# A graph-attention kernel: each gather waits for its own slot and for an expansion six items back

## The chip, the cores and the metric

The kernel runs on one core of one Trainium2 chip. The metric is the device time of the whole program in microseconds (us). Before the change the median of three runs is 797.24 us (794.15 to 797.53).

## The reference

The input is 1250 nodes with 256 float32 features and 40000 edges (src, dst), sorted by dst. Two layers follow each other, each on a layer-normalised copy of its input and added back to it:

```python
# layer 1: GATv2 attention over the edges, 4 heads of 64
xl = (x @ W_l); xr = (x @ W_r)
e = xl[src] + xr[dst]
e = where(e >= 0, e, 0.2 * e)
score = einsum('ehd,hd->eh', e, att)
alpha = softmax of score over the edges of one dst
out = segment_sum(alpha * xl[src], dst) + bias
h = elu(out) + x;  result = layernorm(h) * gamma + beta
# layer 2: mixture of 64 experts (256 -> 512 -> 256), top 2 per node
```

## The kernel before, in words

Edges are cut into items of 128 edges; every item belongs to one window of 128 destination nodes. There are 322 items, in 108 steps (also called groups) of U = 3 (the last step has one). The attention phase is a software pipeline over these steps, with one program written out for each engine.

- **GpSimd (POOL)** fetches `xl[src]`: one indirect DMA per item (`gather_group`, L141 to L146) brings 128 rows of 264 floats from the table `xl_tab` into `G[:, g % RG, ...]`, a ring of RG = 26 slots of three items. Steps 0 to 3 (AHEAD = 4) are gathered ahead of the attention phase, all others in its gpsimd block. Each gather adds 16 to the semaphore `gathered[g % 8]`.
- **VectorE (DVE)** builds a one-hot matrix MT of the step's destinations (L883).
- **TensorE (PE)**, in `expand` (L699 to L714), sums into a PSUM bank of `psE` three bf16 products MT x xr (L708) and then the gathered item times the identity (L713): this is `xl[src] + xr[dst]`. With u == 0 it waits for all gathers of the step (L712). The last product adds one to `expanded`. An item's two L713 matmuls are called its expansion here.
- **ScalarE (ACT)** copies `psE` out (L798), VectorE multiplies it by the attention vector (`attend`, L889, two inputs from SBUF) and reduces it to scores (L897).
- For every block of nine steps (27 items) a chain of small operations among VectorE, TensorE and ScalarE turns the scores into `alpha`, including maxima and sums over segments.
- LAG = 20 steps after its expansion a step is aggregated: VectorE (`weight`, L907, two inputs from SBUF) and ScalarE (L834) multiply `G` by alpha into `msg`, and TensorE adds it into `agg` (`aggregate`, L716 to L731, matmul L726). After that its slot of `G` is free.

TensorE's program of step s is: expand (s,0), aggregate (s-20,0), expand (s,1), aggregate (s-20,1), and so on, with the block chain's transposes between; where (s-20) is a multiple of nine the three aggregations come after the three expansions.

What lets GpSimd go (its block at L683): steps 4 to 7 wait for nothing; steps 8 to 25, once per step, for `consumed`, which TensorE raises with the last bf16 product of item (s-8, 1); steps from 26, once per step, for `freed >= s - 24`, which aggregations with u == 0 raise (L731), so for the first aggregation of step s-25, which TensorE does in its step s-5. Step 20 also waits for `marks_out`.

When the last gather has landed, SyncE clears 4 MB of `xs_d` in DRAM (L120) for the second layer. The attention phase ends with a barrier. Then come the router, the scatter of nodes to experts and the experts, whose weights (L110, L115) are requested from the start of the router phase on.

Of the kernel before, what the change touches and what calls it, by code (L numbers as in the profile page):

```python
# [29 lines left out]
DX = HEADS * HX  # L30
# [4 lines left out]
U = 3  # L35
B = 27
NI = -(-(TILES + NW - 1) // B) * B
NB, GPB = NI // B, B // U
# [5 lines left out]
STEPS = NI // U  # L44
# [15 lines left out]
NP = NE // 2 + 1  # L60
LASTP, OVP = NP - 1, NP // 2
RING = 18
RG, GS, AHEAD = 26, 8, 4
LAG = 20
RM, RT, RL, RA = LAG + 2, 4, 3, 4
LEAD = 2
# [1 line left out]
CHUNKS, RC = STEPS // CG, 3  # L68
assert STEPS % CG == 0 and CG * RC >= GPB
NV = TILES + NW - 1  # L70
assert NV > (STEPS - 1) * U and RG - LAG <= GS and LAG >= 2 * GPB + LEAD
RP, FIRST = RING // 2 + 1, 17
XR, YR, RR = RP, 4, 8
ON_PE = (1, 3, 5, 7)
# [56 lines left out]
def items(g):  # L131

    return min(U, NV - g * U)


def fetched_rows(g):

    return 16 * (g // GS * U + items(g))


def gather_group(nc, G, xl_tab, srcI, gathered, g):  # L141

    for u in range(items(g)):
        nc.gpsimd.indirect_dma_start(out=G[:, g % RG, u * DX:(u + 1) * DX], out_offset=None, in_=xl_tab,  # L144
                                     in_offset=bass.IndirectOffsetOnAxis(ap=srcI[:, g * U + u:g * U + u + 1], axis=0)
                                     ).then_inc(gathered[g % GS], 16)  # L146


def load_windows(eng, regs, row):

    eng.load(regs, row)
    return [eng.snap(x, min_val=0, max_val=NW - 1) for x in regs]
# [406 lines left out]
def graph_phase(nc, v):  # L559
# [5 lines left out]
    with ExitStack() as ctx:  # L565
# [3 lines left out]
        def sem(name):  # L569
            return ctx.enter_context(nc.semaphore(name))  # L570
# [25 lines left out]
        psE = ctx.enter_context(nc.psum_tensor("psE", [P, 2, 512], F32))  # L596
# [2 lines left out]
        colC, colD, colR, alphaT = psS[0:RB, 368:370], psS[0:RB, 370:372], psS[:, 372:372 + HEADS], psS[:, 384:384 + RB]  # L599

        onehot, expanded, evacuated = sem("onehot"), sem("expanded"), sem("evacuated")
        consumed, freed = sem("consumed"), sem("freed")
        att_mul, scored, weighted, shared, agged = sem("att_mul"), sem("scored"), sem("weighted"), sem("shared"), sem("agged")
        dv = sem("dv_graph")
        rows_set, marks_out = sem("rows_set"), sem("marks_out")
# [77 lines left out]
        @block.gpsimd  # L683
        def _(g):

            for s in range(AHEAD, STEPS):
                if GS <= s < RG:
                    g.wait_ge(consumed, s - GS + 1)
                if s == RG - MG:
                    g.wait_ge(marks_out, 16 * 7)  # L690
                if s >= RG:
                    g.wait_ge(freed, s - RG + 2)
                gather_group(nc, G, xl_tab, srcI, gathered, s)

        @block.tensor
        def _(pe):
            windows = [[pe.alloc_register(f"window{k}_{u}") for u in range(WPAD)] for k in range(2)]

            def expand(s, u, w):  # L699

                i, e = s * U + u, (s * U + u) % 2
                if u == 0:
                    pe.wait_ge(onehot, s + 1)
                if i >= 2:
                    pe.wait_ge(evacuated, i - 1)
                mt = MT[s % RT][:, u * P:(u + 1) * P]
                for j in range(3):
                    last = nc.tensor.matmul(psE[:, e, 0:DX], mt, xr3[:, bass.ds(w * (3 * DX) + j * DX, DX)], start=(j == 0), stop=False)  # L708
                if u == 1:
                    last.then_inc(consumed, 1)  # L710
                if u == 0:
                    pe.wait_ge(gathered[s % GS], fetched_rows(s))  # L712
                nc.tensor.matmul(psE[:, e, 0:DX], ident[:, :], G[:, s % RG, u * DX:(u + 1) * DX], start=False, stop=True  # L713
                                 ).then_inc(expanded, 1)  # L714

            def aggregate(s, u, w):  # L716

                if u == 0:
                    pe.wait_ge(weighted, s + 1)
                    if s % GPB == 0 and s > 0:  # L720
                        pe.wait_ge(rescaled, s // GPB)
                if u >= items(s):
                    return
                if u == U - 1:
                    pe.wait_ge(shared, s + 1)
                last = nc.tensor.matmul(agg[:, bass.ds(w * D, D)], M[:, s % RM, u * P:(u + 1) * P],  # L726
                                        msg[:, s % RA, u * D:(u + 1) * D], start=False, stop=False, skip_group_check=True)
                if u == items(s) - 1:
                    last.then_inc(agged, 1)
                elif u == 0:  # L730
                    last.then_inc(freed, 1)  # L731

            def turn_scores(b):
                pe.wait_ge(scored, GPB * (b + 1))
                nc.tensor.transpose(psS[0:RB, 0:P], S[:, b % 2, :, :].rearrange("p h j -> p (h j)"), ident[:, :]).then_inc(scores_ps, 1)

            def turn_ends(b, r):
                pe.wait_ge(ends_set, 2 * b + r + 1)
                first, last = (endc[:, 1:2], endc[:, 0:1]) if r else (tot[:, 0:1], fwd[:, P - 1:P])
                nc.tensor.transpose(rowF, last, ident[0:RB, 0:RB])  # L740
                nc.tensor.transpose(rowB, first, ident[0:RB, 0:RB]).then_inc(rows_ps, 1)

            def turn_carry(b, r):
                pe.wait_ge(carried, 4 * b + 2 * r + 2)
                of = csum if r else cmax
                nc.tensor.transpose(colC[:, 0:1], of[0:1, 0, 0:RB], ident[0:1, 0:1])
                nc.tensor.transpose(colD[:, r:r + 1], of[0:1, 0, BJ:BJ + RB], ident[0:1, 0:1])
                nc.tensor.transpose(colC[:, 1:2], of[0:1, 1, 1:RB + 1], ident[0:1, 0:1]).then_inc(cin_ps, 1)

            def turn_alpha(b):  # L750
                pe.wait_ge(alpha, b + 1)
                nc.tensor.matmul(colR, one[:, :], rsel[:, :], start=True, stop=True)
                nc.tensor.transpose(alphaT, X[:, :], ident[0:RB, 0:RB]).then_inc(alpha_ps, 1)

            nxt = load_windows(pe, windows[0], wrow[0:1, 0, :])
            for s in range(STEPS + LAG):
                b, k = s // GPB - 1, s % GPB
                now = nxt
                late = s > LAG and (s - LAG) % GPB == 0
                for u in range(U):  # L760
                    if s < STEPS and u < items(s):
                        expand(s, u, now[u])
                    if u == 0 and s + 1 < STEPS + LAG:
                        nxt = load_windows(pe, windows[(s + 1) % 2], wrow[0:1, s + 1, :])
                    if (s, u) == (1, 0):
                        pe.wait_ge(marked, 3)
                        for j in range(NW * D // 512):
                            nc.tensor.matmul(agg[:, j * 512:(j + 1) * 512], zero[:, :], zero[:, :].unsqueeze(1).broadcast_to([P, 512 // P, P]),
                                             start=True, stop=False, skip_group_check=True)
                    if 0 <= b < NB:  # L770
                        if (k, u) == (1, 0):
                            turn_scores(b)
                        if (k, u) == (2, 1):
                            turn_ends(b, 0)
                        if (k, u) == (3, 1):
                            turn_carry(b, 0)
                        if (k, u) == (5, 1):
                            turn_ends(b, 1)
                        if (k, u) == (6, 1):
                            turn_carry(b, 1)  # L780
                        if (k, u) == (8, 0):
                            turn_alpha(b)
                    if s >= LAG and not late:
                        aggregate(s - LAG, u, now[WPAD // 2 + u])
                if late:
                    for u in range(U):
                        aggregate(s - LAG, u, now[WPAD // 2 + u])
# [1127 lines left out]
```

## Time and profile before

| | before |
|---|---|
| median of 3 runs | 797.24 us |
| the profiled execution | 796.24 us |
| its span, first to last instruction | 794.3 us |
| PE busy | 681.9 us (86%) |
| DVE busy | 566.9 us (71%) |
| ACT busy | 445.2 us (56%) |
| POOL busy | 429.8 us (54%) |
| gathers (L144) | 322, mean 1129 ns |

Busy time is the share of the span in which an engine runs an instruction. The attention phase of the trace goes from about 54 to 548 us, the router phase to about 604 us, the experts to the end. A line of the timeline gives the start, the length, the engine, the source line, the operation, and in brackets how long the engine was idle before it and what ended that.

### The profile page before, as it was taken

How to read it: one execution, taken by the hardware profiler on the slowest of the kernel's cores; microseconds unless marked ns; L12 is line 12 of the kernel's file. 1: busy time of each engine (PE TensorE's matmuls, PEld its weight loads, DVE VectorE, ACT ScalarE, POOL GpSimd, SP SyncE). 2: the span in 40 equal slices, each digit the busy share in tenths (PEclk: the TensorE clock that was granted, in tenths of full speed). 3: DMA queues.
4: the chain of work that ended last, by engine and by line, in shares of the span. 5: the costliest groups of instructions: out<-in, count | busy, mean ns of one | idle time of the engine just before them, and what ended most of it. 6: DMA issues, size and time to landing. Idle time of an engine off the chain costs nothing. (4 is left out here: it accounts for less than half of the span.)

```text
span 794.3 us, 13624 instructions
## 1 busy us (share of the span) xinstructions
PE 681.9 (86%) x3817; PEld 464.4 (58%) x3818; DVE 566.9 (71%) x1355; ACT 445.2 (56%) x1359; POOL 429.8 (54%) x403
## 2 busy tenths in 40 slices
PE   3938887999998999899989999779563999999995
PEld 2824554766676766677767676556341555555553
DVE  5659887898897988798989798866884333343333
ACT  0427675878786878687878787844331211111120
POOL 1468777787778787877787777102262111112110
PEclk9969999999999999999999999998555999999998
DMA  4445644444443435344435343752997999999996
GB/s 134 98 122 165 150 129 110 115 115 124 116 127 101 128 105 130 100 124 111 132 98 135 107 124 93 143 97 93 411 411 253 295 369 380 373 370 373 375 363 214
DMA packets 66647, 149.14 MB, mean 188 GB/s; under 512 B 17229, under 2 KB 34589, under 8 KB 66544
## 3 DMA queue, kind: packets, MB, share of 16 engines
q1 hardware_dynamic: 45696, 95.05, 35.8%
q0 software_dynamic: 18288, 50.79, 23.2%
q10 hardware_dynamic: 2592, 2.43, 1.0%
q8 instruction: 37, 0.61, 0.3%
q14 instruction: 34, 0.28, 0.1%
HBM read 133.18 MB, written 15.35 MB: 187 GB/s over the span
## 5 line engine op out<-in xcount | busy, mean ns | idle before, releaser
L144 POOL DMA_INDIRECT G<-xl_tab,srcI x322 | 363.7, 1129 | 107.3 <-issue 94.2
L713 PE MATMUL psE<-G,ident 128*128 128x264 f32 x644 | 202.6, 397 | 19.0 <-DMA G<-xl_tab,srcI 18.8
L726 PE MATMUL agg<-msg,M 128*128 128x256 f32 x644 | 189.7, 394 | 13.7 <-issue 7.6
L798 ACT ACTIVATE L<-psE 128x264 f32<-128x264 f32 x322 | 124.4, 386 | 111.8 <-PE psE L713 105.9
L708 PE MATMUL psE<-xr,MT 128*128 x966 | 166.8, 282 | 21.3 <-DVE MT L883 13.3
L708 PEld LDWEIGHTS psE<-xr,MT 128*128 128x128 bf16 x966 | 95.5, 99 | 83.4 <-issue 37.7
L726 PEld LDWEIGHTS agg<-msg,M 128*128 128x128 f32 x644 | 116.4, 192 | 42.4 <-issue 27.3
L834 ACT ACTIVATE msg<-G,A 128x64 f32<-128x64 f32 x428 | 129.5, 336 | 1.3 <-PE agg L726 0.9
L807 ACT ACTIVATE M<-iota,relc 128x128 f32<-128x128 f32 x324 | 126.8, 391 | 0.0
L889 DVE TENSOR_TENSOR L<-L,attb 128x792 f32<-128x792 f32 x108 | 105.1, 973 | 18.1 <-ACT L L798 15.7
L713 PEld LDWEIGHTS psE<-G,ident 128*128 128x128 f32 x644 | 99.9, 195 | 29.6 <-DMA G<-xl_tab,srcI 25.0
L1648 POOL DMA_INDIRECT yk_d<-Y,row x33 | 31.7, 960 | 143.6 <-DVE Y L1805 131.2
L897 DVE TENSOR_REDUCE S<-L 128x12 f32<-128x792 f32 x108 | 105.7, 979 | 3.4
L1805 DVE COPY Y<-psY 128x256 f32<-128x256 f32 x32 | 13.6, 425 | 89.9 <-PE psY L1702 89.9
L907 DVE TENSOR_TENSOR msg<-G,A 128x512 f32<-128x512 f32 x108 | 74.0, 685 | 3.4 <-PE agg L726 2.9
L812 ACT ACTIVATE M<-M,unit 128x384 f32<-128x384 f32 x108 | 65.4, 606 | 0.0
L1683 PE MATMUL psH<-w,xT 128*64 128x512 f32 x240 | 60.6, 627 | 0.0
L1864 ACT COPY hraw<-psH 128x512 f32<-128x512 f32 x33 | 19.3, 585 | 69.2 <-PE psH L1683 69.2
L1697 PE MATMUL psY<-w,hid 128*64 128x256 f32 x480 | 57.0, 380 | 0.0
L1697 PEld LDWEIGHTS psY<-w,hid 128*64 128x64 f32 x480 | 34.4, 137 | 29.2 <-issue 16.0
L1857 ACT COPY xT<-psXe 128x256 f32<-128x256 f32 x33 | 12.3, 372 | 68.2 <-PE psXe L1661 59.1
L883 DVE TENSOR_SCALAR MT<-relb,prow 128x384 bf16<-128x384 int8 x108 | 44.4, 412 | 0.2 <-DVE unit L1055 0.2
(304 smaller groups left out, 691.0 us busy)
## 6 DMA issues: line engine op xcount, KB each, us to landing
w<-in_L_ffn_W SPq DMA_DIRECT2D x120, 512.0 KB, 14.7
relb<-rel_d SPq DMA_DIRECT2D x36, 144.0 KB, 3.2
G<-xl_tab,srcI POOLq DMA_INDIRECT x322
tabs<-tab_d SPq DMA_DIRECT2D x48, 98.2 KB
xs_d<-zslot SPq DMA_DIRECT2D x4, 1032.0 KB, 14.6
X<-xs_d SPq DMA_DIRECT2D x58, 64.5 KB, 13.7
xn<-in_L_ffn_W SPq DMA_DIRECT2D x6, 512.0 KB, 13.6
h_in<-in_L_ffn_W SPq DMA_DIRECT2D x6, 512.0 KB, 14.4
```

What stands on the lines that cost most here:

```text
L144: nc.gpsimd.indirect_dma_start(out=G[:, g % RG, u * DX:(u + 1) * DX], out_offset=None, in_=xl_tab, in_offset=bass.IndirectOffsetOnAxis(ap= ...
L708: last = nc.tensor.matmul(psE[:, e, 0:DX], mt, xr3[:, bass.ds(w * (3 * DX) + j * DX, DX)], start=(j == 0), stop=False)
L713: nc.tensor.matmul(psE[:, e, 0:DX], ident[:, :], G[:, s % RG, u * DX:(u + 1) * DX], start=False, stop=True).then_inc(expanded, 1)
L726: last = nc.tensor.matmul(agg[:, bass.ds(w * D, D)], M[:, s % RM, u * P:(u + 1) * P], msg[:, s % RA, u * D:(u + 1) * D], start=False, stop ...
L798: nc.scalar.activation(L[s % RL][:, u * DX:(u + 1) * DX], psE[:, e, 0:DX], ACT.Relu).then_inc(evacuated, 1)
L807: nc.scalar.activation(M[:, s % RM, u * P:(u + 1) * P], iota32[:, :], ACT.Square, bias=relc[:, i:i + 1]).then_inc(placed, 1)
L812: nc.scalar.activation(M[:, s % RM, :], M[:, s % RM, :], ACT.Relu, bias=unit[:, 0:1], scale=-1.0).then_inc(placed, 1)
L834: last = nc.scalar.activation(msg[:, s % RA, u * D + h * HD:u * D + (h + 1) * HD], G[:, s % RG, u * DX + h * HX:u * DX + h * HX + HD], ACT ...
L889: V.tensor_tensor(every, every, attb[:, :].unsqueeze(1).broadcast_to([P, U, DX]), ALU.mult).then_inc(att_mul, 1)
L897: V.tensor_reduce(S[:, b % 2, :, 1 + k * U:1 + (k + 1) * U].rearrange("p h u -> p u h"), L[s % RL][:, :].rearrange("p (u h f) -> p u h f", ...
L907: V.tensor_tensor(msg[:, s % RA, 0:n * D].rearrange("p (q d) -> p q d", d=HD), G[:, s % RG, 0:n * DX].rearrange("p (q f) -> p q f", f=HX)[ ...
L1697: last = nc.tensor.matmul(psY[part(h), b, 0:D], hid[:, b, m * P + h * CAP:m * P + (h + 1) * CAP], w2[2 * r + h][:, m, :], start=(m == 0), ...
```

## The change

The wait once per step is replaced by waits once per gather, in a new function `room(s, u)` that `gather_group` calls ahead of each gather. It waits for the expansion of item (s-2, u), for every step from 4 on (LOOK = 2 steps, six items), and from step 26 on for the aggregation of the item that held the same place of the ring, (s-26, u). The semaphore `consumed` is gone, and `freed` is now raised by every aggregation except the last of a step.

```diff
-RG, GS, AHEAD = 26, 8, 4
+RG, GS, AHEAD, LOOK = 26, 8, 4, 2
...
-def gather_group(nc, G, xl_tab, srcI, gathered, g):
+def gather_group(nc, G, xl_tab, srcI, gathered, g, room=None):
 
     for u in range(items(g)):
+        if room is not None:
+            room(g, u)
...
+            def room(s, u):
+
+                if s >= AHEAD and s >= LOOK:
+                    g.wait_ge(expanded, (s - LOOK) * U + u + 1)
+                if s >= RG and u < U - 1:
+                    g.wait_ge(freed, (s - RG) * (U - 1) + u + 1)
+                if s >= RG and u == U - 1:
+                    g.wait_ge(agged, s - RG + 1)
+
             for s in range(AHEAD, STEPS):
-                if GS <= s < RG:
-                    g.wait_ge(consumed, s - GS + 1)
                 if s == RG - MG:
                     g.wait_ge(marks_out, 16 * 7)
-                if s >= RG:
-                    g.wait_ge(freed, s - RG + 2)
-                gather_group(nc, G, xl_tab, srcI, gathered, s)
+                gather_group(nc, G, xl_tab, srcI, gathered, s, room)
...
-                    last = nc.tensor.matmul(psE[:, e, 0:DX], mt, xr3[:, bass.ds(w * (3 * DX) + j * DX, DX)], start=(j == 0), stop=False)
-                if u == 1:
-                    last.then_inc(consumed, 1)
+                    nc.tensor.matmul(psE[:, e, 0:DX], mt, xr3[:, bass.ds(w * (3 * DX) + j * DX, DX)], start=(j == 0), stop=False)
...
                 if u == items(s) - 1:
                     last.then_inc(agged, 1)
-                elif u == 0:
+                else:
                     last.then_inc(freed, 1)
```

## Rows read from the trace of the kernel before

**Rows 1.** The page: its span, and from part 5 the group of gathers.
```profile
span 794.3 us, 13624 instructions
...
L144 POOL DMA_INDIRECT G<-xl_tab,srcI x322 | 363.7, 1129 | 107.3 <-issue 94.2
```

**Rows 2.** Busy time by stretch: length, then us busy and instructions of each engine.
```profile
54.50:500.60 446.10, 408.35 (x2255) 296.34 (x2256) 387.19 (x762) 346.39 (x1107) 351.83 (x310) 0.98 0.45 119
```

**Rows 3.** Waits from 54.5 to 501 us: us in total, times, longest us.
```profile
POOL G L144 <- issue: 90.9, 298, 0.3
PEld psE L713 <- DMA G<-xl_tab,srcI: 25.0, 23, 2.4
```

**Rows 4.** Timeline: gather 12, expansion 6, TensorE's first wait for a gather.
```profile
54.51 0.95 POOL L144 DMA_INDIRECT G<-xl_tab,srcI  x1 [3.40 <-POOLq L247]
...
63.12 0.61 PE L713 MATMUL psE<-G,ident 128*128 128x264 f32 x2
...
112.55 0.71 PE L713 MATMUL psE<-G,ident 128*128 128x264 f32 x2 [1.45 <-DMA G<-xl_tab,srcI]
```

**Rows 5.** Gathers begun by 138.7 us (L144 alone, from the span's start).
```profile
0.00:138.70 138.70, 78.04 (x72) 0.93 0.49 130
```

**Rows 6.** The same of L713: PE matmuls, then PEld, two for each expansion.
```profile
0.00:138.70 138.70, 42.60 (x130) 21.15 (x130) 0.93 0.49 130
```

**Rows 7.** Timeline where GpSimd is furthest ahead, twice.
```profile
138.66 0.95 POOL L144 DMA_INDIRECT G<-xl_tab,srcI  x1 [0.30 <-issue]
...
140.26 0.61 PE L713 MATMUL psE<-G,ident 128*128 128x264 f32 x2
...
362.98 0.95 POOL L144 DMA_INDIRECT G<-xl_tab,srcI  x1 [0.30 <-issue]
...
364.51 0.61 PE L713 MATMUL psE<-G,ident 128*128 128x264 f32 x2
```

**Rows 8.** Timeline of TensorE around its pause at 83 us.
```profile
82.37 0.61 PE L713 MATMUL psE<-G,ident 128*128 128x264 f32 x2
...
85.60 0.84 PE L708 MATMUL psE<-xr,MT 128*128 x3 [2.62 <-issue]
...
86.23 1.09 PE L713 MATMUL psE<-G,ident 128*128 128x264 f32 x2
```

**Rows 9.** Timeline in the experts: a waiting indirect DMA and what releases it.
```profile
649.54 0.42 DVE L1805 COPY Y<-psY 128x256 f32<-128x256 f32 x1 [2.95 <-PE psY L1702]
650.24 0.96 POOL L1648 DMA_INDIRECT yk_d<-Y,row  x1 [3.99 <-DVE Y L1805]
```

**Rows 10.** Timeline, two expansions with TensorE unhindered.
```profile
257.88 0.61 PE L713 MATMUL psE<-G,ident 128*128 128x264 f32 x2
...
259.09 0.61 PE L713 MATMUL psE<-G,ident 128*128 128x264 f32 x2
```

**Rows 11.** Timeline around a long gather, the third of its step.
```profile
284.86 2.44 POOL L144 DMA_INDIRECT G<-xl_tab,srcI  x1 [0.30 <-issue]
284.90 0.68 DVE L907 TENSOR_TENSOR msg<-G,A 128x512 f32<-128x512 f32 x1
...
285.50 0.98 DVE L889 TENSOR_TENSOR L<-L,attb 128x792 f32<-128x792 f32 x1
...
289.14 0.30 PEld L713 LDWEIGHTS psE<-G,ident 128*128 128x128 f32 x2 [0.46 <-DMA G<-xl_tab,srcI]
```

**Rows 12.** Timeline, the gather ahead of which GpSimd has two waits.
```profile
122.72 1.29 POOL L144 DMA_INDIRECT G<-xl_tab,srcI  x1 [0.30 <-issue]
```

**Rows 13.** DMA in 40 slices from 500 to 560 us, busy tenths.
```profile
DMA  2229999999999999950000000000000013899999
```

**Rows 14.** Timeline from the clears to the first expert weights.
```profile
502.72 1.41 SPq L120 DMA_DIRECT2D xs_d<-zslot  x2
...
539.71 7.93 PE L726 MATMUL agg<-msg,M 128*128 128x256 f32 x36
...
550.32 0.59 SPq L110 DMA_DIRECT2D w<-in_L_ffn_W  x1
```

More of the change, by code:

```diff
@@ L70 @@
 NV = TILES + NW - 1
-assert NV > (STEPS - 1) * U and RG - LAG <= GS and LAG >= 2 * GPB + LEAD
+assert NV > (STEPS - 1) * U and LOOK <= RG - LAG <= GS and LAG >= 2 * GPB + LEAD
 RP, FIRST = RING // 2 + 1, 17
@@ L601, in graph_phase @@
         onehot, expanded, evacuated = sem("onehot"), sem("expanded"), sem("evacuated")
-        consumed, freed = sem("consumed"), sem("freed")
+        freed = sem("freed")
         att_mul, scored, weighted, shared, agged = sem("att_mul"), sem("scored"), sem("weighted"), sem("shared"), sem("agged")
```

## The prediction

> **What bounds the kernel now.** Read the page's header and its group of gathers first [rows 1]. The reader is to see that GpSimd's 54% of the span says little: 322 gathers of 1129 ns, with idle time before them that no other engine ends ("issue"). Then read busy time by stretch for the stretch in which the gathers run [rows 2]: in 446.10 us GpSimd begins 310 gathers and is busy 351.83 us, that is 1.135 us each. The view of waits adds that nearly every gap is the same 0.30 us of issue [rows 3]. 310 x (1.135 + 0.30) = 444.9 us of 446.1: GpSimd never waits for anybody there. TensorE is busy 408.35 us in it, and waits up to 2.4 us at a time for a gather to land [rows 2, 3]. So attention goes at GpSimd's pace, 446.1 / 310 = 1.44 us an item, although TensorE does an item in 259.09 - 257.88 = 1.21 us where nothing holds it [rows 10]. GpSimd's lead over TensorE is a store, filled while TensorE stands still and eaten while it runs.
>
> What is not at the bound: in the tail the last gathers are long done. The clears of xs_d are issued at 502.72 and the DMA engines fall silent at 500 + 18 x 1.5 = 527 us, while TensorE aggregates until 547.6 and the first expert weights are asked for at 550.32 [rows 13, 14]. The clears have 20 us to spare, and everything behind the barrier starts when the aggregations end. A delay of the last expansion therefore comes out at the end of the kernel one to one.
>
> **The change, part by part.** I count gathers and expansions from 0.
>
> *The aggregation waits* (`freed`, `agged`): item (s-26, u) is aggregated in TensorE's step s-6, item (s-2, u) expanded in its step s-2, and TensorE works in order. The new wait on the expansion is always later, so these cost nothing by their condition.
>
> *The expansion wait.* Gather n may start once expansion n-6 has ended. The release reaches GpSimd 0.28 us after the releasing instruction's end: VectorE's copy ends at 649.96, the waiting DMA starts at 650.24 [rows 9]. So the question for each gather is whether the trace of before has it earlier than (end of expansion n-6) + 0.28.
>
> (a) The start. Gather 12, the first of step 4, begins at 54.51 [rows 4]. It will wait for expansion 6, which ends at 63.12 + 0.61 = 63.73, so it starts at 64.01: 9.50 us later. Expansions 0 to 6 use gathers that are made before and don't move. Is it hidden? Today TensorE is short of a gather for the first time at 112.55, since it begins with 12 items in store [rows 4]. But GpSimd has no idle time between 54.5 and 112.55, nor later, in which to make good 9.5 us; at 112.55 TensorE will miss them all. The cover lasts only until the store is eaten.
>
> (b) The pause at 83 us. TensorE stands from expansion 24 to 25, 86.23 - 82.37 = 3.86 us, with no releaser in the trace [rows 8]. Today GpSimd works through this and gains. With at most six items of lead it can use about one gather of it (0.95 + 0.30 = 1.25), then waits: 2.6 us. If the pause is tied to a moment and not to a place in the program, it costs 0. I take 2.6, as TensorE's idle time there is named "issue", which goes with the program.
>
> (c) The rises later. Whenever the block chain holds TensorE, GpSimd draws ahead. At 138.7 us it has begun 72 gathers and TensorE 65 expansions [rows 5, 6]; gather 71 starts at 138.66, expansion 65 ends at 140.26 + 0.61 = 140.87, so it will be 140.87 + 0.28 - 138.66 = 2.49 us late [rows 7]. Counted in the same way, gather 226 starts at 362.98 and expansion 220 ends at 364.51 + 0.61 = 365.12: 2.42 us [rows 7]. Between two moments at which TensorE waits for a landing (25 of the 108 steps have it), only the worst gather counts: a delay of GpSimd passes through to TensorE in full at the next such moment and can't be had back. Read in this way the stretches between starvations after the first give 2.49, 0.11, 0.72, 1.44, 0.70, 1.26, 2.42, 0.44 and 0.79 us, the gathers being 71, 109, 125, 152, 185, 206, 226, 287 and 298 (the first and the seventh are the rows shown). Sum 10.4 us.
>
> (d) More wait instructions. 310 gathers get a wait, most of them two. Where today two waits stand ahead of a gather (step 20), its gap is 0.30 us as everywhere [rows 12]. I take 0, since a satisfied wait is fetched beside the running gather. The other end is 0.06 us for each, a fifth of that gap, an estimate for what a wait could add that isn't hidden: 19 us.
>
> (e) Length of the gathers. The plain ones take 0.95, the mean in the stretch is 1.135 [rows 2, 4], so 310 x 0.185 = 57 us are stretch. Its source is seen where a gather meets VectorE's two-input multiplications: the one at 284.86 lasts 2.44 us, over L907 and L889 back to back, until 0.82 us after L889's end [rows 11]. The change moves GpSimd against VectorE. A gather released by the last expansion of a step starts 0.28 us behind it, ScalarE's copy and then L889 follow at about 0.4 us, so some would now meet L889; others that met it will not. I take 0 as the sum, with -12 to +12 as ends: a fifth of the 57 us either way, as only part of the gathers gets a new phase.
>
> The Trainium skill, "SBUF — State Buffer", section "Who interferes with whom", says that `tensor_tensor` did not stall a DMA of GpSimd in a probe, because making descriptors needs the write side of the shared port, but also that a two-input instruction contends with a GpSimd instruction that reads SBUF. By the first sentence (e) would be 0 from both sides; by the second, which the 2.44 us gather above bears out (an indirect DMA reads its indices from SBUF), the ends stay. The sum is the same by both.
>
> What TensorE's margin becomes: at the limit the third gather of step s starts 0.28 us after the end of expansion (s-2, 2). In the trace such a landing follows the end of the gather by 289.14 - (284.86 + 2.44) = 1.84 us [rows 11], so undisturbed it lands 0.28 + 0.95 + 1.84 = 3.07 us after that expansion; it is wanted 4 x 1.21 - 0.61 = 4.23 us after [rows 10]. Two steps of lead are thus enough for a plain gather, and 1.16 us are left for a stretched one. A 2.44 us gather then costs TensorE 0.3 us where a fuller store hid it. That makes the loss come earlier rather than larger, but it is a reason to lean upward in the range.
>
> **Sum.** 9.5 + 2.6 + 10.4 = 22.5 us. The profiled execution takes 796.24 (span 794.3 and 1.9 around it), which gives 818.7. It lies 1.0 below the median of 797.24; on that the forecast is 819.7, so 820 us.
>
> **Rivals.** By 0.5%, 4 us, this kernel's measurement can tell a change from none.
>
> 1. Faster, by phase. The waits could tie gathers to TensorE's rhythm so that they pass VectorE's L889 and L907 by. It decides if more than 22.5 of the 57 us of stretch go, 40%. If 30 go: 797.2 + 22.5 - 30 = 790 us. For it: the long gathers are all at such meetings. Against it: except at the places of (a) to (c) GpSimd remains back to back and has no choice of phase. 7%.
>
> 2. No change: the lead at the start is made good somewhere, for instance because TensorE's early steps are held by other work, and the later rises are harmless. Then 797 us. Against it is rows 2, a GpSimd with no spare time. 4%.
>
> 3. Only the start counts, and less than all: the later pauses are shared out between engines that catch up. 9.5 us less some stretch, 802 to 807 us. For it: after each rise many gathers land well before they are wanted. Against it: that reserve is gone at the next starvation, and the worst-gather reading already spends it. 6%.
>
> 4. Dear waits: each gather pays for its wait instructions, (d)'s 19 us on top, 839 us. 5%.
>
> The forecast, GpSimd losing 12 to 37 us of time it can't have back, has 78%; its own range is 808 to 834. With rival 3 the range of 8 in 10 becomes 805 to 834. Faster 0.07, same 0.04, slower 0.89.
>
> **What will show it.** In the trace after: gather 12 starts at about 64 us with TensorE's L713 as releaser; the total idle of L144 that ends on TensorE is 20 to 27 us, a third or more of it before 70 us; TensorE is short of a gather before 100 us instead of at 112.55; the mean gather stays within 1.09 to 1.18 us; the last gather starts some 22 us later than 499.3; from the last expansion to the end nothing changes in length. The prediction is wrong in its mechanism if the last gather begins before 509 us, and wrong in (e) if the mean falls under 1.06 us. It is wrong in (d) if the gap ahead of unheld gathers is over 0.30 us.

## The result and the profile after

The changed kernel takes 821.5 us (median of 10 runs, 810.69 to 826.0), the kernel before 794.35 us (10 runs, 789.99 to 803.16): ratio 1.0313, 95% interval 1.0268 to 1.0357. The ratios here and below leave out executions in a slower state (among them two of the changed kernel, and two of the six of the kernel called "lead 6 after the start only"), which the medians include, so a ratio can differ a little from the quotient of two medians. The profiled execution takes 822.26 us with a span of 820.0, against 796.24 and 794.3 before. The line numbers of the changed kernel are shifted: L146 is L144 of before, L718 is L713, L731 is L726, L894 is L889, L912 is L907.

The page of the changed kernel, its span and the group of gathers, answers to [rows 1]:

```profile
span 820.0 us, 13868 instructions
...
L146 POOL DMA_INDIRECT G<-xl_tab,srcI x322 | 361.3, 1122 | 135.3 <-PE psE L718 68.5
```

GpSimd's idle time before gathers went from 107.3 to 135.3 us, +28.0; its busy time in them from 363.7 to 361.3, -2.4. Together +25.6 us, and the span grew by 25.7. The releaser named is now PE psE, the expansion.

The timeline of the changed kernel from 62 to 80 us (GpSimd, TensorE and one line of VectorE) answers to [rows 4]:

```profile
63.36 0.61 PE L718 MATMUL psE<-G,ident 128*128 128x264 f32 x2
...
64.24 1.83 POOL L146 DMA_INDIRECT G<-xl_tab,srcI  x1 [13.12 <-PE psE L718]
64.28 0.98 DVE L894 TENSOR_TENSOR L<-L,attb 128x792 f32<-128x792 f32 x1
...
67.72 2.27 POOL L146 DMA_INDIRECT G<-xl_tab,srcI  x1 [0.30 <-issue]
...
74.82 1.25 PE L718 MATMUL psE<-G,ident 128*128 128x264 f32 x2 [5.24 <-DMA G<-xl_tab,srcI]
...
76.34 0.94 POOL L146 DMA_INDIRECT G<-xl_tab,srcI  x1 [1.86 <-PE psE L718]
...
76.52 1.09 PE L718 MATMUL psE<-G,ident 128*128 128x264 f32 x2
...
77.88 0.94 POOL L146 DMA_INDIRECT G<-xl_tab,srcI  x1 [0.60 <-PE psE L718]
...
78.06 1.09 PE L718 MATMUL psE<-G,ident 128*128 128x264 f32 x2
```

Gather 12 starts 64.24 - (63.36 + 0.61) = 0.27 us after the end of expansion 6 and 9.73 us later than before. It starts 0.04 us ahead of the attention multiplication and lasts 1.83 us. TensorE waits 5.24 us for it and its fellows, and its next expansions take 1.09 us instead of 0.61; gathers now follow expansions at that slower pace. Busy time by stretch shows why (the third number from the end is the granted clock, the next the busy share of the DMA engines):

```profile
70.00:75.00 5.00, 0.18 (x1) 0.18 (x2) 4.70 (x11) 0.00 (x0) 3.58 (x3) 0.79 0.78 196
74.80:76.60 1.80, 1.78 (x6) 1.14 (x7) 0.00 (x0) 0.50 (x2) 0.26 (x1) 0.50 0.80 203
76.60:79.60 3.00, 3.00 (x12) 1.95 (x11) 0.00 (x0) 1.78 (x6) 1.81 (x3) 0.50 0.22 56
```

After its stand of 5.24 us TensorE was granted 0.50, that is 1.2 GHz. The stand is longer than the late start of the gathers alone makes it. The step's third gather ends at 67.72 + 2.27 = 69.99 and TensorE goes on 4.83 us later, where the prediction had 1.84 us for a landing. The DMA engines are busy 78% of the time then; that this is what delays the landing was not tested.

The view of waits of the changed kernel, whole span, answers to [rows 3] (which are of 54.5 to 501 us):

```profile
POOL G L146 <- PE psE L718: 68.5, 126, 13.1
...
POOL G L146 <- issue: 56.1, 181, 1.3
PEld psE L718 <- DMA G<-xl_tab,srcI: 46.6, 38, 5.4
```

GpSimd waits for TensorE, and TensorE waits for gathers 38 times instead of 23, 46.6 us instead of 25.0. The end of the phase, in the timeline, answers to [rows 14]:

```profile
562.79 10.52 PE L731 MATMUL agg<-msg,M 128*128 128x256 f32 x48
...
575.99 0.59 SPq L110 DMA_DIRECT2D w<-in_L_ffn_W  x1
```

TensorE's last aggregation ends at 573.31 (547.64 before) and the first expert weights are requested at 575.99 (550.32 before): both 25.67 us later. From there to the end of the span it is 244.0 us in both. The delay passes to the end unchanged. In the other kernels of the table below, the span grows by as much as the last gather is late to within 1.6 us, except without slot waits, where it grows by 4 us more.

### The profile page after: what moved, and what is told of

It is laid out like the page before. It is cut to its first block and busy times, and to the rows that moved or that the text cites. A ratio compares the mean times of both kernels' runs of the same rounds, so it can differ in the third digit from the quotient of the medians.

```text
span 820.0 us, 13868 instructions
## 1 busy us (share of the span) xinstructions
PE 688.1 (84%) x3817; PEld 464.3 (57%) x3818; DVE 569.0 (69%) x1355; ACT 446.9 (55%) x1359; POOL 428.4 (52%) x403
## 3 DMA queue, kind: packets, MB, share of 16 engines
q0 software_dynamic: 18288, 50.79, 22.5%
q10 hardware_dynamic: 2592, 2.43, 1.0%
## 5 line engine op out<-in xcount | busy, mean ns | idle before, releaser
L146 POOL DMA_INDIRECT G<-xl_tab,srcI x322 | 361.3, 1122 | 135.3 <-PE psE L718 68.5
L718 PE MATMUL psE<-G,ident 128*128 128x264 f32 x644 | 206.6, 403 | 36.7 <-DMA G<-xl_tab,srcI 36.4
L731 PE MATMUL agg<-msg,M 128*128 128x256 f32 x644 | 190.8, 395 | 14.5 <-issue 9.4
L731 PEld LDWEIGHTS agg<-msg,M 128*128 128x128 f32 x644 | 116.0, 192 | 45.3 <-issue 30.1
L894 DVE TENSOR_TENSOR L<-L,attb 128x792 f32<-128x792 f32 x108 | 105.2, 974 | 39.7 <-ACT L L803 39.3
L718 PEld LDWEIGHTS psE<-G,ident 128*128 128x128 f32 x644 | 101.1, 197 | 51.3 <-DMA G<-xl_tab,srcI 46.6
L912 DVE TENSOR_TENSOR msg<-G,A 128x512 f32<-128x512 f32 x108 | 74.0, 685 | 3.4 <-PE agg L731 2.9
L1869 ACT COPY hraw<-psH 128x512 f32<-128x512 f32 x33 | 19.4, 586 | 68.5 <-PE psH L1688 68.5
L1702 PEld LDWEIGHTS psY<-w,hid 128*64 128x64 f32 x480 | 34.2, 137 | 29.7 <-issue 15.4
## 6 DMA issues: line engine op xcount, KB each, us to landing
X<-xs_d SPq DMA_DIRECT2D x58, 64.5 KB, 13.7
```

Of the source, the lines that this page charges most:

```text
L894: V.tensor_tensor(every, every, attb[:, :].unsqueeze(1).broadcast_to([P, U, DX]), ALU.mult).then_inc(att_mul, 1)
L912: V.tensor_tensor(msg[:, s % RA, 0:n * D].rearrange("p (q d) -> p q d", d=HD), G[:, s % RG, 0:n * DX].rearrange("p (q f) -> p q f", f=HX)[ ...
L1702: last = nc.tensor.matmul(psY[part(h), b, 0:D], hid[:, b, m * P + h * CAP:m * P + (h + 1) * CAP], w2[2 * r + h][:, m, :], start=(m == 0), ...
```

## Experiments

Each is compared with the kernel before, run on the same chip. "Held" is GpSimd's idle time before gathers beyond the 107.3 us of before, "busy" the change of its busy time in gathers from 363.7 us; both are on the page's line of gathers, and their sum is, to within 0.4 us, how much later the last gather starts.

| kernel | ratio (95%) | held | busy | last gather |
|---|---|---|---|---|
| full change | 1.0313 (1.0268 to 1.0357) | +28.0 | -2.4 | +25.6 |
| lead 18 items | 1.0011 (0.9975 to 1.0046) | +0.1 | -0.2 | -0.2 |
| lead 9 items | 1.0082 (1.0048 to 1.0117) | +7.0 | -3.7 | +3.3 |
| lead 6 at the start only | 1.0197 (1.0152 to 1.0243) | +15.4 | -1.7 | +13.7 |
| lead 6 after the start only | 1.0149 (1.0085 to 1.0213) | +21.8 | -5.6 | +16.2 |
| full change, no slot waits | 1.0364 (1.0309 to 1.0419) | +30.9 | +1.2 | +32.4 |

**Waits that never hold.**

```diff
-RG, GS, AHEAD, LOOK = 26, 8, 4, 2
+RG, GS, AHEAD, LOOK = 26, 8, 4, 6
```

> The changed kernel with LOOK = 6: every gather still has its own two waits, but they let GpSimd go 18 items ahead instead of 6. The largest lead in the trace of before is 14, so no wait should hold. Theory (the loss is GpSimd held by the expansion wait): gather 12 starts at 54.5 us again, idle time of L146 ended by TensorE's L718 is none beyond the 0.30 us of each gather, time as before, ratio 0.997 to 1.003. Rival (the wait instructions themselves cost, 0.06 us or so for each of 310 gathers): 10 to 20 us of the 26 us of loss remain, ratio 1.012 to 1.025, and the median gap ahead of a gather is over 0.30 us.

Measured: 796.69 us, ratio 1.0011. The page's span and its line of gathers:

```profile
span 794.0 us, 13868 instructions
...
L146 POOL DMA_INDIRECT G<-xl_tab,srcI x322 | 363.5, 1129 | 107.4 <-issue 49.1
```

The program has as many instructions as the full change (13868) and the idle time of before. So the wait instructions are free, and so is the condition on the slot; the lead of six items makes the loss.

**Held at the start only, and held after the start only.** The diff is the first kernel; the second has s >= 14 in place of s < 14.

```diff
-                if s >= AHEAD and s >= LOOK:
-                    g.wait_ge(expanded, (s - LOOK) * U + u + 1)
+                look = LOOK if s < 14 else 6
+                if s >= AHEAD and s >= look:
+                    g.wait_ge(expanded, (s - look) * U + u + 1)
```

> The changed kernel with the lead of six items only for steps below 14 (items 12 to 41), and 18 items from step 14 on. Theory: GpSimd loses 9.7 us at gather 12 and 5 to 6 us more up to item 41 and nothing later, so the last gather starts 14 to 16 us later than before; ratio 1.017 to 1.021. Rival (the start is made good later, since GpSimd may then go up to 18 items ahead): ratio under 1.008, and the loss sits in the rises of the later blocks.

Measured: 811.31 us, ratio 1.0197, inside the band, and nothing is made good although GpSimd may go 18 items ahead from step 14 on. The page's line:

```profile
L146 POOL DMA_INDIRECT G<-xl_tab,srcI x322 | 362.0, 1124 | 122.7 <-PE psE L719 53.3
```

15.4 us of holding; the last gather starts 13.7 us later, 0.3 us under the band given for it.

> The changed kernel with 18 items of lead for steps below 14 and the lead of six items only from step 14 on. Theory: gather 12 starts at 54.5 us; only the rises behind block chains are cut, 10 to 13 us, ratio 1.012 to 1.017, and with the other half (lead of six only at the start) it adds up to the 26 us of the full change within 4 us. Rival (one loss hides the other): this one alone loses as much as the full change, or nearly nothing.

Measured: 812.51 us, ratio 1.0149. The page's line:

```profile
L146 POOL DMA_INDIRECT G<-xl_tab,srcI x322 | 358.1, 1112 | 129.1 <-issue 58.2
```

The time is inside the band and the halves add up in the ratios, 1.0197 + 1.0149 against 1.0313 (3.5% against 3.1%). But the profile misses the expectation: 21.8 us are held where 10 to 13 were expected, part of it given back by shorter gathers (-5.6 us), and the last gather starts 16.2 us later. With the other half that makes 29.9 us against 25.6, 0.3 us outside the 4 us allowed. The timeline of this kernel around 268 us shows where the reading from the trace of before was too small:

```profile
265.31 1.09 PE L719 MATMUL psE<-G,ident 128*128 128x264 f32 x2
...
266.67 0.94 POOL L146 DMA_INDIRECT G<-xl_tab,srcI  x1 [2.17 <-PE psE L719]
...
268.37 1.09 PE L719 MATMUL psE<-G,ident 128*128 128x264 f32 x2
...
269.73 0.94 POOL L146 DMA_INDIRECT G<-xl_tab,srcI  x1 [2.12 <-PE psE L719]
```

Expansions take 1.09 us there and follow each other at 3.06 us, so GpSimd is held about 1.8 us (beyond its 0.30) twice in a row. These are expansions 145 and 146 and gathers 151 and 152. The same two expansions in the kernel before:

```profile
254.03 1.08 PE L713 MATMUL psE<-G,ident 128*128 128x264 f32 x2
...
256.66 0.61 PE L713 MATMUL psE<-G,ident 128*128 128x264 f32 x2
```

There, too, TensorE had waited for a gather just before (1.94 us) and ran the first of the two at half pace, but the second took 0.61 us again and followed after 2.63 us; the reading gave 1.44 us of holding at this place. What the low clock takes from such a place thus differs between kernels, and the trace of before doesn't tell it.

**Nine items of lead.**

```diff
-RG, GS, AHEAD, LOOK = 26, 8, 4, 2
+RG, GS, AHEAD, LOOK = 26, 8, 4, 3
```

> The changed kernel with LOOK = 3, nine items of lead. Read from the trace of before in the same way (end of expansion n-9 plus 0.28 us against the start of gather n), only the start is held, 6.6 us at gather 13, and no later rise. Theory: the last gather starts 6 to 8 us later, ratio 1.007 to 1.011. Rival (the phase of GpSimd against VectorE sets the loss, not the held time): the mean gather moves by more than 0.02 us and the ratio isn't tied to the held time.

Measured: 802.51 us, ratio 1.0082. Held 7.0 us, 6.3 of them at gather 12 and 0.3 behind gather 41: as read. The last gather misses the expected 6 to 8 us: the profiled execution has gathers shorter by 0.011 us each (1118 against 1129 ns), 3.7 us in all, so its last gather comes only 3.3 us later, while the timed runs lie at the expected ratio. The held time is what was forecast; the length of the gathers moves by a few us from kernel to kernel beside it.

**Without the slot waits.**

```diff
-                if s >= RG and u < U - 1:
-                    g.wait_ge(freed, (s - RG) * (U - 1) + u + 1)
-                if s >= RG and u == U - 1:
-                    g.wait_ge(agged, s - RG + 1)
```

> The changed kernel without its waits for the aggregation (freed, agged), which the wait on the later expansion covers: one wait for each gather instead of two. Theory: the expansion wait alone makes the loss, ratio 1.027 to 1.036 as with both. In the full change three gathers (125, 218 and 311, 93 apart) start 1.3 to 1.8 us late with no other engine as releaser; if that is the fetching of GpSimd's own program, which now has fewer instructions, the places move and there are fewer of them, worth 1 to 2 us of last gather. Rival (the slot waits carry part of the loss): ratio under 1.02.

Measured: 827.47 us, ratio 1.0364 (1.0309 to 1.0419), against 1.0313 (1.0268 to 1.0357) with them: the loss is there in full without the slot waits (the two intervals overlap, and the upper end of the expectation, 1.036, is just passed). The second part of the expectation failed. The same gathers, 125, 218 and 311, still start late, 1.60 us after the expansion that releases them. Number 218 in the timeline of this kernel:

```profile
373.35 0.61 PE L714 MATMUL psE<-G,ident 128*128 128x264 f32 x2
373.45 0.94 POOL L146 DMA_INDIRECT G<-xl_tab,srcI  x1 [0.30 <-issue]
...
375.55 0.94 POOL L146 DMA_INDIRECT G<-xl_tab,srcI  x1 [1.16 <-PE psE L714]
```

Gather 217 ends at 374.39, so 218 could start at 374.69, and expansion 212, which releases it, had ended at 373.35 + 0.61 = 373.96; it starts at 375.55. With one wait ahead of a gather or two, it is the same gathers, 93 apart, so the delay doesn't follow the count of instructions. It doesn't follow the count of gathers alone either: in the changed kernel with gathers left out (below) it is the 125th and the 225th of those made, counted from 0, that start 2.43 and 1.99 us after their expansion, while number 218 starts after 0.27. What it is stays open.

**GpSimd relieved.** In both kernels the third gather of every step from step 26 on is left out, so 241 gathers are made.

```diff
+def fetched(g):
+    return items(g) if g < RG else min(2, items(g))
...
-    return 16 * (g // GS * U + items(g))
+    return 16 * sum(fetched(h) for h in range(g % GS, g + 1, GS))
...
-    for u in range(items(g)):
+    for u in range(fetched(g)):
```

> The kernel before with the third gather of every step from step 26 on left out (it makes 240 gathers or so instead of 322; the expansion then reads what the slot held). Theory (GpSimd's pace bounds attention): two gathers a step take 2.9 us of GpSimd against 3.7 to 3.9 us of TensorE a step, so from item 78 on TensorE sets the pace; 446 us of attention become 405 to 425, ratio 0.95 to 0.975, and TensorE waits for no gather there. Rival (TensorE and the block chain bound, GpSimd only looks full): ratio above 0.99.

Measured: 761.59 us, ratio 0.9563 (0.9532 to 0.9594). Taking 81 gathers from GpSimd makes the kernel 34 us faster, as expected of an engine that sets the pace. (It also takes their traffic from the DMA engines, which were busy 45% of the stretch in [rows 2]; no run separates the two.) Busy time by stretch, to compare with [rows 2]:

```profile
160.00:476.00 316.00, 309.54 (x1805) 240.84 (x1804) 299.13 (x581) 272.62 (x898) 172.07 (x155) 1.00 0.39 99
```

TensorE is now busy 98% of it, GpSimd 54%, and the waits of this stretch have no line in which TensorE waits for a gather.

> The changed kernel with the same third gathers left out. Theory: with GpSimd no longer the bound, being held at six items costs nothing after item 78; against the thinned kernel of before only the losses of the start and of items 42 to 77 are left, 14 to 19 us of the 26. Rival (two steps of lead are too short for the latency of a gather, whatever GpSimd's load): TensorE waits for landings in the later blocks as often as in the full change and the difference of the two thinned kernels stays about 26 us.

Measured: 782.2 us, ratio to the kernel before 0.9805 (0.9768 to 0.9842): 20.6 us more than the thinned kernel of before, 1.6 us above the band. Where the loss lies is in the timelines: expansion 78 starts at 156.6 us in the thinned kernel of before and at 177.2 in the thinned changed one, 20.6 us later, and from there to the last expansion it is 319.9 us in the first and 315.8 in the second. (The two profiled executions are 24.1 us apart, since what follows the last expansion is 7.8 us longer in the second; and in the full pair, whose program is nearly the same up to there, expansion 78 is 16.6 us later and not 20.6. Single executions differ by some us in this way, so the 1.6 us above the band say little.) Behind item 78 the six-item limit costs nothing once GpSimd has time to spare, although it still holds:

```profile
POOL G L151 <- PE psE L723: 125.3, 125, 2.1
...
PEld psE L723 <- DMA G<-xl_tab,srcI: 2.4, 2, 2.1
```

These are waits of the thinned changed kernel from 160 to 500 us: GpSimd waits 125 times for an expansion, TensorE twice for a gather. A lead of two steps is long enough for the latency there. The wait costs where it stops the engine that is the bound.

**Three more gathers ahead of the phase.**

```diff
-RG, GS, AHEAD = 26, 8, 4
+RG, GS, AHEAD = 26, 8, 5
```

> The kernel before with AHEAD = 5: three more gathers ahead of the attention phase, in the 3.4 us in which GpSimd today idles until 54.5 us. Theory (every microsecond of GpSimd before its last gather counts one to one, as it did when 9.7 us were taken away): the last gather starts 2.5 to 3.5 us earlier, ratio 0.995 to 0.998. Rival (the extra gathers hold up the barrier ahead of the attention phase, or the time goes into longer gathers): ratio 1.000 or above.

Measured: 795.25 us, ratio 0.9988 (0.9963 to 1.0013): no change that can be told, the rival's case. GpSimd's timeline in this kernel:

```profile
54.42 0.95 POOL L144 DMA_INDIRECT G<-xl_tab,srcI  x1 [0.30 <-issue]
58.97 0.95 POOL L144 DMA_INDIRECT G<-xl_tab,srcI  x1 [3.60 <-POOLq L247]
```

The 3.4 us gap that stands ahead of 54.51 in [rows 4] has moved with the gathers (3.60 us ahead of 58.97). The first expansion starts at 60.13 us instead of 55.67. GpSimd didn't wait for the others at the barrier, they waited for it; there was no idle time to fill.

**Three items of lead, and the same with a busy TensorE.**

```diff
-RG, GS, AHEAD, LOOK = 26, 8, 4, 2
+RG, GS, AHEAD, LOOK = 26, 8, 4, 1
```

> The changed kernel with LOOK = 1, three items of lead. Theory, by the margin: the third gather of a step then starts 0.28 us after the last expansion of the step before and lands 0.95 + 1.84 us later, 3.07 us in all, where TensorE wants it 0.6 us after; so each step takes about 3.1 us of waiting and 3.1 to 3.7 us of expanding, 6.2 to 6.8 us instead of 4.3, and 104 steps lose 200 to 260 us: ratio 1.25 to 1.33. Rival (the latency is overlapped by the first two gathers of the step): ratio under 1.15.

Measured: 1176.32 us, ratio 1.477. The direction and the chain of latency are as said, but it is 380 us and not 200 to 260. The timeline between two steps at the full clock:

```profile
400.08 0.71 PE L718 MATMUL psE<-G,ident 128*128 128x264 f32 x2 [2.30 <-DMA G<-xl_tab,srcI]
...
404.11 0.95 POOL L146 DMA_INDIRECT G<-xl_tab,srcI  x1 [0.30 <-PE psE L718]
...
406.91 0.71 PE L718 MATMUL psE<-G,ident 128*128 128x264 f32 x2 [2.34 <-DMA G<-xl_tab,srcI]
```

A step takes 406.91 - 400.08 = 6.83 us, and TensorE starts 2.80 us after the step's last gather does. That is the upper end of the expected step and would make 104 x (6.83 - 4.24) = 270 us, 4.24 us being the mean step before (expansion 12 at 69.3 us, expansion 321 at 505.8, 103 steps). But the mean step here is (892.4 - 76.1) / 103 = 7.93 us, another 1.1 us. Part of that is the clock: from 90 to 150 us the mean granted clock is 0.71, and a step with expansions at half pace (granted 0.77 on average) is 128.36 - 121.10 = 7.26 us long:

```profile
121.10 0.71 PE L718 MATMUL psE<-G,ident 128*128 128x264 f32 x2 [2.40 <-DMA G<-xl_tab,srcI]
...
122.60 1.09 PE L718 MATMUL psE<-G,ident 128*128 128x264 f32 x2
...
128.36 0.71 PE L718 MATMUL psE<-G,ident 128*128 128x264 f32 x2 [2.51 <-DMA G<-xl_tab,srcI]
```

The page's line of gathers in this kernel:

```profile
L146 POOL DMA_INDIRECT G<-xl_tab,srcI x322 | 316.8, 984 | 543.0 <-PE psE L718 521.3
```

A gather now takes 984 ns on average and not 1129, which is 47 us less in all and most of the 57 us of stretch in the prediction's (e). Fewer of them meet VectorE's two-input multiplications now (106 against 203 behind the twelfth). The stretch can thus nearly go, but in this kernel at the price of waits that cost far more than it gives.

The next kernel is this one with TensorE kept busy ahead of the wait. The added matmuls write into the PSUM bank in which the sum of the item is being made, and the result is no longer that of the layer: the kernel serves for its time alone.

```diff
+                if u == 0 and s >= AHEAD:
+                    for j in range(36):
+                        nc.tensor.matmul(psE[:, e, 384:512], zero[:, :], zero[:, :], start=True, stop=True, skip_group_check=True)
                 if u == 0:
                     pe.wait_ge(gathered[s % GS], fetched_rows(s))
```

> The kernel with LOOK = 1, and from step 4 on 36 matmuls of 128 columns of zeros (into an unused part of a PSUM bank) ahead of TensorE's wait for a step's gathers, where TensorE idles 2.3 us a step otherwise. They add work and release nobody earlier. Theory (part of the loss of a held GpSimd is that TensorE, idle in between, is granted the lower clock and then expands at half speed, which holds GpSimd longer): granted clock above 0.95 where it was 0.71 to 0.87, and the time falls from 1176 to 1080 to 1120 us although TensorE does more. Rival (the clock doesn't matter, only latency): the time stays or rises.

Measured: 1136.65 us (ratio 1.4264), 40 us less than without the added matmuls, though TensorE does more (two executions of each, on two chips on which the kernel before takes 796.04 and 795.98 us). Busy time by stretch of this kernel, then of the one without them:

```profile
90.00:150.00 60.00, 46.23 (x440) 34.64 (x440) 23.29 (x41) 24.27 (x65) 26.62 (x27) 0.94 0.30 79
```

```profile
90.00:150.00 60.00, 36.54 (x126) 21.38 (x126) 21.57 (x46) 21.92 (x58) 22.68 (x24) 0.71 0.30 76
```

The clock rises from 0.71 to 0.94, just short of the 0.95 that was expected. The sign is the theory's, the size is short of it: 40 us where 56 to 96 were expected. Of the 380 us at three items of lead the clock thus explains some 40 and the latency of a step about 270; the remaining 70 were not taken apart.

## The prediction, point by point

The forecast was 820 us, 22.5 us over before on the profiled execution; the profiled executions differ by 26.0 us, the ratio says 24.9. That 820 came so near to 821.5 is luck in part: it was reckoned from 797.24, the median of three executions, and the kernel before takes 794.35 in the ten beside the changed one.

- *What bounds the kernel*: right. Taking away gathers gains 34 us, and the 25.6 us by which the last gather is late come out at the end one to one.
- *(a) the start*, 9.50 us: measured 9.73, with a release of 0.27 us. It was not made good: in the kernel held only at the start nothing is won back behind gather 41.
- *(b) the pause*, 2.6 us: gather 28 has 2.02 us of idle time at it, gather 29 another 0.56, that is 2.0 us beyond their 0.30 each. But the reason given for the term, that the pause goes with its place in the program, is wrong. Before, it lay between expansions 24 and 25 [rows 8]; now it lies between 21 and 22, and 4.75 us later in time:

```profile
90.35 0.84 PE L715 MATMUL psE<-xr,MT 128*128 x3 [2.03 <-issue]
```

So it is tied neither to a place nor to a moment; what it waits for is open. The term was also too narrow. All gathers from 13 to 41 are held 5.4 us: 18 to 20 (2.1 us) since TensorE, short of a gather, stood until 74.82 and came back at 1.2 GHz, and 33 to 36 (1.3 us) in the same way. The sum had TensorE's intervals fixed at those of before.
- *(c) the later rises*, 10.4 us: gathers from 42 on are held 12.8 us. Up to 3.0 us of these are the three gathers with a late start that no row of before could show, as GpSimd there was never held. The rest, 9.8 us, is near the 10.4 of the reading as a sum, but it isn't at the places that were read, so that this agreement is luck in part. Gathers 70 and 71 are held 0.7 us where 2.49 were read, and gather 226 not at all where 2.42 were; gathers 80 to 104 are held 3.6 us where nothing was read, and 205 to 207 2.8 us where 1.26 were. Gathers 82 and 226 of the changed kernel:

```profile
171.22 1.32 POOL L146 DMA_INDIRECT G<-xl_tab,srcI  x1 [2.00 <-PE psE L718]
...
389.24 1.29 POOL L146 DMA_INDIRECT G<-xl_tab,srcI  x1 [0.30 <-issue]
```

The trace of before shows that GpSimd has no spare time for such holds; where and how long TensorE makes them depends on when it is short of a gather, and the change itself moves that (expansions 12, 21, 27 and 33 now wait for gathers, where the first to do so was 48).
- *(d) wait instructions*, 0: right. The kernel with all waits and no holding is at 1.0011, and unheld gathers keep their 0.30 us.
- *(e) length of gathers*, 0: measured -2.4 us in the profile of the full change, -5.6 to +1.2 in the others of the table. These few us are inside the -12 to +12 of the term; whether they come from the phase against VectorE no run shows. The phase can be worth much more, 47 us at three items of lead. Gather 12 shows the other side: it now meets the attention multiplication and lasts 1.83 us instead of 0.95.
- *The margin*: right in sign. The thinned pair shows that six items are enough for the latency behind item 78. At gather 14 they were not, as the landing took 4.83 us and not 1.84 and the gather itself 2.27. The reason to lean upward that was given, stretched gathers falling on TensorE, is there in its 38 waits for gathers instead of 23.
- *What will show it*: gather 12 at 64 us, first shortage before 100 us (74.82), mean gather 1122 ns, same length from the last expansion to the end: as written. The last gather is 25.6 us later where some 22 were written, and GpSimd's idle time that ends on the expansion is 68.5 - 126 x 0.30 - 3.1 (the gap at the barrier, in both kernels) = 27.6 us where 20 to 27 were.

So the sum missed 3 us of 25, and came this near with (b) at half of what it measured and the holds of (c) mostly at other places: both terms were read from a trace in which TensorE is never slowed by the change itself.

## What to carry to other kernels

An engine whose gaps are all the same short "issue" gap is full, whatever its busy share says. Where everything behind it waits for it, as here, a wait that holds it is paid at the end, and a store of work that it built up while its consumer stood still is not waste. Before a lead is shortened, compare in the trace, instruction by instruction, when the new releaser ends with when the work now starts: the largest differences between starvations of the consumer, added up, estimate the price. Here this gave the sum within 3 us, but not the places, since the shorter lead moved the starvations and TensorE's low clock behind them. A limit on the lead is free only where the limited engine has time to spare, as with a third of the gathers gone.

## What the runs showed of the hardware

- TensorE's clock enters a chain of waits: after a stand of 5.24 us it was granted 0.50 and its two-matmul expansion took 1.09 us instead of 0.61, which holds GpSimd longer. With three items of lead, keeping it busy with matmuls of zeros made the kernel 40 us faster.
- An indirect DMA of 128 rows takes GpSimd 0.95 us and a gap of 0.30. Behind the twelfth gather of the kernel before, the 203 that overlap one of VectorE's two-input multiplications (L889, L907) by more than 0.1 us take 1.23 us on average, the other 107 take 0.95; with three items of lead only 106 overlap.
- A held indirect DMA starts 0.27 us after its releaser ends, but every 93rd gather (125, 218, 311) took 1.6 to 2.1 us, in the five kernels held at six or three items at these places (the full change, the one without slot waits, held after the start only, and both with three items of lead), with one wait or two. With gathers left out it was 125 and 225. Where GpSimd isn't held, gathers 125, 218 and 311 have their plain 0.30 us gap. The cause is open.
- The landing of a gather's data took 4.83 us behind its end where the DMA engines were busy 78% of the time, and 1.84 in [rows 11].
